# Where the order scatters, the run gathers and the histogram's loads are issued, in a one-core graph and expert layer

## The chip, the cores and the metric

The program runs on one core of one Trainium2 chip. The metric is device time in microseconds, from one launch. Three runs of the kernel before are shown; the profile is of a fourth execution.

## The reference, cut to what matters

The layer has a graph part, an attention mix and a mixture of experts. The change touches what prepares the graph part and the row statistics that the mix needs.

```python
xn = layernorm(x)                                  # x [6250, 256]
row, col = concat(src, loop), concat(dst, loop)    # 100,000 edges sorted by dst, and 6250 self loops
deg = segment_sum(1, col); dinv = rsqrt(deg); symw = dinv[row] * dinv[col]
for l in range(3):
    bases = xn_l @ Wb[l]; comb = xn_l @ Wc[l] + bc[l]
    agg = [mean, max, sum, sym-weighted sum over incoming edges of bases[row]]
    h = einsum(comb, agg) + bias                   # then batch norm and leaky relu
# mix: k and v of each head are layer-normalised, kv = sum over rows of k (x) v / N
# then experts: top 2 of 8, 256 -> 1024 -> 256
```

In this kernel the three layers' `xn @ Wb` and `xn @ Wc` are made in one pass, since each layer reads the same input.

## The kernel before, in words

The program is a row of stages, each a block in which the five engines run their own instruction streams and meet at its end. Between two blocks SyncE (SP) clears the semaphores of the stage.

**Histogram** (`phase_histogram`, L223). The degree of each node is counted by matmuls of one-hot rows. 800 edge columns are taken 16 at a time, 50 half-steps: GpSimd (POOL) makes a difference (L328), ScalarE (ACT) squares it and turns it into a one-hot (L413, L415), VectorE (DVE) makes the other one-hot (L355), TensorE (PE) multiplies 16 times (L428). Two buffers each. Behind the loop DVE works out the rank of each node by degree, one long chain (L360 to L400). SP issues all direct transfers: `dst`, `src` to `srcp_d`, the whole of `x` (6250 KB, L281), 20 node weights and biases (`load_node_weights`, L462), two paddings of `srcp_d`, then, after `s_pad` reaches 48, `runs_d` (L289): 100,352 rows of 48 neighbouring indices, written from DRAM to DRAM. Behind that stand the stores of `dinv` (L291, after ACT's root) and of `rank` (L293, after DVE's L394), and SP waits for both.

**Nodes** (`phase_nodes`, L479). 50 tiles of 125 nodes, software-pipelined in pairs by `pipelined` (L112): the first three pairs of DVE's steps are written out and hold the row statistics of later tiles, the rest is a loop. Per tile t: DVE normalises x (L601), PE transposes it (L795) and multiplies it by `wb`, the k and v columns of `wqkv`, and `wc` (L810, L815, L821); ACT copies the first product out (L761) and SP stores it to `tab_d` (L549), DVE adds the bias to k and v (L612), ACT squares (L769), DVE sums per head (L617), ACT takes the root, DVE the reciprocal (L624). DVE may not overwrite `kv` before POOL has scaled the tile two before (`s_nrm`). POOL's stream is one Python loop over t, L693 to L717:

```python
order scatter of tile t                     # L695, indirect DMA: 128 rows of 16 B to order_d by rank
wait s_rec >= t + 1                         # DVE's reciprocal of tile t
kn = k * gd (L704); vn = v * gd (L706)      # both scalings, then PE's kv sum (L786) may run
wait s_w0, s_wa; scatter w of tile t (L710) # combination weights to w_d by rank
v_sum += vn (L716)
```

POOL ends by waiting for all 50 order scatters. SP in this stage loads `dinv` and `rank` back (L534, L535), and stores `xn_d` (L539) and `tab_d` for each tile; DVE may not overwrite an `xn` buffer before its store has landed.

**Tables** (`phase_tables`, L850). SP loads `order_d` three times in three layouts: `raw`, `most_in` (contiguous pieces) and `by_tile` (L889: per partition 50 pieces of 16 B). All three must be in (`s_in` 48) before DVE takes `ids` and the first edge of each row, `start_i` (L922 to L924). POOL then gathers `runs` (L907): 50 indirect DMAs, each 128 rows of `runs_d`. DVE meanwhile does the counts and the valid mask (L925 to L969), then waits for the 50 gathers (L970), copies the half that belongs to the other 64 partitions to `away` (L974), SP swaps it (L892, L893), and DVE ends with distances and `idx` (L979 to L990).

**Graph, mix, route, experts, copy out** follow, and are not edited.

Of the kernel before, what the change touches and what calls it, by code (L numbers as in the profile page):

```python
# [11 lines left out]
FP32 = mybir.dt.float32  # L12
# [130 lines left out]
def build(nc, a, out):  # L143
# [42 lines left out]
    with top:  # L186
# [11 lines left out]
        with ExitStack() as early:  # L198
            kvbd = keep(early, "kvbd", [128, CH, 128])
            with ExitStack() as nodes:  # L200
# [4 lines left out]
                phase_nodes(nc, phase, a, d, ident, x_sb[0:P], kvbd, rank_t, node_row, nodew, s_w, s_bias)  # L205
            stats = keep(early, "bn_stats", [128, 2 * L, 3 + RT, 6])
            mixw = mix_weights(lambda name, shape: keep(early, name, shape))
            with ExitStack() as graph:
                tables = graph_tables(lambda name, shape, dt=FP32: keep(graph, f"g_{name}", shape, dt))
                phase_tables(nc, phase, d, ident, tables, ids, s_run)  # L210
                phase_graph(nc, phase, a, d, ident, x_mem, stats, tables, mixw)
# [11 lines left out]
def phase_histogram(nc, phase, a, d, ident, x_sb, rank_t, node_row, s_run, weights, s_w, s_bias):  # L223
# [3 lines left out]
    with phase("h", clear=True) as (c, sb, ps, sm):  # L227
# [48 lines left out]
        def _(sp):  # L276
# [4 lines left out]
            sp.dma_start(x_sb[:, :, :], a["x"].rearrange("(p t) c -> p t c", t=NT)).then_inc(s_x, 16)  # L281
            load_node_weights(sp, a, weights, s_w, s_bias)
# [120 lines left out]
        def _(act):  # L403
            act.wait_ge(s_gp, 9)
# [13 lines left out]
            nc.scalar.activation(deg[:, :], deg[:, :], ACT.Sqrt).then_inc(s_res, 1)  # L418

# [42 lines left out]
def load_node_weights(sp, a, weights, s_w, s_bias):  # L462

    wb, wc, wqkv, b_kv, ln_g, ln_b, kln, bc = weights
    for k in range(CH):
        sp.dma_start(wb[:, k], a["L0_gnn_Wb"][:, k * 128:(k + 1) * 128, :].rearrange("l p w -> p l w")).then_inc(s_w, 16)
        sp.dma_start(wc[:, k], a["L0_gnn_Wc"][:, k * 128:(k + 1) * 128, :].rearrange("l p w -> p l w")).then_inc(s_w, 16)
        sp.dma_start(wqkv[:, k], a["L0_mix_w_qkv"][k * 128:(k + 1) * 128, :]).then_inc(s_w, 16)
    sp.dma_start(b_kv[:, :], a["L0_mix_b_qkv"].rearrange("(o n) -> o n", o=1).to_broadcast([P, 3 * C])).then_inc(s_bias, 16)
    for j, n in enumerate("kv"):  # L470
        sp.dma_start(ln_g[:, j, :], a[f"L0_mix_{n}ln_g"].rearrange("(o n) -> o n", o=1).to_broadcast([128, HC])).then_inc(s_bias, 16)
        sp.dma_start(ln_b[:, j, :], a[f"L0_mix_{n}ln_b"].rearrange("(o n) -> o n", o=1).to_broadcast([128, HC])).then_inc(s_bias, 16)
    for j, n in enumerate("gb"):
        for q in range(4):
            sp.dma_start(kln[32 * q:32 * q + 32, j:j + 1], a[f"L0_mix_kln_{n}"].rearrange("(p o) -> p o", o=1)).then_inc(s_bias, 16)
    sp.dma_start(bc[:, :], a["L0_gnn_bc"].rearrange("(o l) n -> o (l n)", o=1).to_broadcast([P, TW])).then_inc(s_bias, 16)


def phase_nodes(nc, phase, a, d, ident, x_sb, kvbd, rank_t, node_row, weights, s_w, s_bias):  # L479
    KV = 2 * C  # L480
    G = 2 * HEADS
    PARTS = ((0, 10), (10, 24), (24, 37), (37, NT))
    wb, wc, wqkv, b_kv, ln_g, ln_b, kln, bc = weights
    with phase("n", clear=True) as (c, sb, ps, sm):
# [8 lines left out]
        v_all = sb("v_all", [128, CH, 128])  # L493
        mv = sb("mv", [P, NT, 2])
# [29 lines left out]
        s_w0, s_wa, s_rank, s_cw, s_acc, s_vs = (sm(n) for n in ("w0", "wa", "rank", "cw", "acc", "vs"))  # L524
# [6 lines left out]

        @block.sync
        def _(sp):
            sp.dma_start(dinv[:, :], d["dinv"][0:N].rearrange("(p t) -> p t", t=NT)).then_inc(s_din, 16)  # L534
            sp.dma_start(rank[:, :], d["rank"][0:N].rearrange("(p t) -> p t", t=NT)).then_inc(s_din, 16)  # L535

# [6 lines left out]
            def step(i, has):  # L543
                for b in range(2):
# [5 lines left out]
            pipelined(sp, None, NT // 2, 1, 1, 0, step)  # L550
# [5 lines left out]
        def _(dve):  # L556
# [68 lines left out]

            def weights(t, b, i, first):
# [29 lines left out]
            pipelined(dve, ch, NT // 2, 3, 1, 2 * 1, step)  # L656
# [28 lines left out]
        def _(pool):  # L685
# [4 lines left out]
            def heads(t2):  # L690
                return t2.rearrange("p (k q c) -> p k q c", k=CH, c=HC)

            for t in range(NT):  # L693
                b = t % 2
                nc.gpsimd.indirect_dma_start(  # L695
                    out=d["order"][:, :], out_offset=bass.IndirectOffsetOnAxis(ap=rank_t[:, t:t + 1], axis=0),
                    in_=node_row[:, t, :], in_offset=None).then_inc(s_order, 16)
# [6 lines left out]
                nc.gpsimd.tensor_tensor(heads(kn[:, b, :]), src[:, :, :, 0, :],  # L704
# [13 lines left out]
            pool.wait_ge(s_order, 16 * HIST_A)  # L718
# [4 lines left out]
        def _(act):  # L723
# [4 lines left out]

            root(0)
# [120 lines left out]
def phase_tables(nc, phase, d, ident, tables, ids, s_run):  # L850
# [1575 lines left out]
```

## Time and profile before

| | us |
|---|---|
| median of three runs | 3517.22 |
| lowest, highest | 3516.62, 3534.47 |
| the profiled execution's own time | 3525.12 |
| its span, first to last instruction | 3523.4 |
| histogram | 0 to 203 |
| nodes | 203 to 499 |
| tables | 499 to 594 |
| graph and all that follows | 594 to 3523 |

The stages follow one another, so what one of the first three ends earlier or later is what the end moves by, as long as the later stages stay as they are. The borders are read from the timeline: the first instruction of the next block on SP or DVE.

### The profile page before, as it was taken

What the parts mean: (1) busy time and instruction counts of PE and PEld (TensorE: products, weight loads), DVE (VectorE), ACT (ScalarE), POOL (GpSimd) and SP (SyncE); (2) the same over time, 40 slices, a digit from 0 to 9 for tenths busy, and PEclk for the clock granted to TensorE, in tenths of its full rate; (3) what the DMA queues carried; (4) which work ended last, traced back from release to release, by engine and by line L of the source; (5) the groups of instructions that cost most, each with busy time, mean ns of one, the idle gap of its engine ahead of it and who ended that gap; (6) DMA issues with size and microseconds to landing.
All of it is one profiled execution on the core that took longest, in us unless ns stands there. A gap on an engine that the chain in (4) does not pass through costs nothing. (4 is left out here: it accounts for less than half of the span.)

```text
span 3523.4 us, 50260 instructions
## 1 busy us (share of the span) xinstructions
PE 2866.5 (81%) x11230; PEld 1872.3 (53%) x11231; DVE 2151.8 (61%) x3946; ACT 1246.4 (35%) x3556; POOL 1862.1 (53%) x1896
## 2 busy tenths in 40 slices
PE   5249951778888899999999966998725999999995
PEld 4225530444445555555555535887403666666664
DVE  9757752667777888889988882445622333333332
ACT  7314420334343444444433413664311222222221
POOL 6218865777777777777777614553372111111111
PEclk8669975889999999999999987997667999999998
DMA  5923323455555556665665526444143222222223
GB/s 150 172 45 91 95 56 72 136 139 159 152 151 140 162 152 176 169 168 165 173 168 158 149 86 198 147 144 154 36 150 90 33 33 33 33 33 33 33 33 92
DMA packets 306293, 401.60 MB, mean 114 GB/s; under 512 B 173242, under 2 KB 231374, under 8 KB 305855
## 3 DMA queue, kind: packets, MB, share of 16 engines
q0 software_dynamic: 102016, 257.25, 28.4%
q1 hardware_dynamic: 196524, 119.88, 13.7%
q10 hardware_dynamic: 7712, 24.04, 1.9%
q14 instruction: 30, 0.25, 0.0%
q8 instruction: 11, 0.18, 0.0%
HBM read 298.20 MB, written 117.99 MB: 118 GB/s over the span
## 5 line engine op out<-in xcount | busy, mean ns | idle before, releaser
L1146 POOL DMA_INDIRECT e_g<-tab_d,e_ib_fix x684 | 718.0, 1050 | 225.1 <-issue 214.2
L1472 PE MATMUL e_p_s<-e_g,e_dg 128*128 128x384 f32 x1888 | 692.3, 514 | 131.2 <-ACT e_dg L1394 105.0
L1472 PEld LDWEIGHTS e_p_s<-e_g,e_dg 128*128 128x128 f32 x1888 | 370.0, 200 | 385.5 <-ACT e_dg L1394 133.6
L2241 POOL DMA_INDIRECT x_d<-f_ys,f_node x100 | 155.1, 1551 | 675.7 <-DVE f_ys L2353 668.5
L1291 DVE TENSOR_TENSOR x_mem<-x_mem,e_g 128x384 f32<-128x384 f32 x744 | 364.5, 549 | 132.0 <-DMA e_g<-tab_d,e_ib 130.3
L1258 DVE TENSOR_TENSOR x_mem<-e_p_w,x_mem 128x1024 f32<-128x1024 f32 x312 | 361.6, 1212 | 72.9 <-ACT x_mem L1446 68.8
L1394 ACT ACTIVATE e_dg<-e_dg,e_g 128x64 f32<-128x64 f32 x948 | 251.2, 336 | 417.9 <-DMA e_g<-tab_d,e_ib 239.4
L2262 PE MATMUL f_p_h<-w,f_xt 128*128 x800 | 361.5, 595 | 8.3 <-issue 8.3
L1483 PE MATMUL e_p_c<-x_mem,e_pick 128*128 128x512 f32 x728 | 331.5, 595 | 2.5 <-DVE x_mem L1258 2.5
L1146 POOL DMA_INDIRECT e_g<-tab_d,e_ib x264 | 273.5, 1036 | 105.3 <-issue 61.2
L1388 ACT ACTIVATE e_dg<-e_e,g_valid 128x64 f32<-128x64 f32 x948 | 250.6, 336 | 92.2 <-PE e_p_s L1472 38.9
L2283 PE MATMUL f_p_y<-x_mem,f_ht 128*128 x1200 | 275.7, 379 | 1.5 <-DVE f_ht L2343 1.5
L2372 DVE TENSOR_TENSOR f_hs<-f_p_h,b 128x512 f32<-128x512 f32 x200 | 138.1, 690 | 194.2 <-PE f_p_h L2262 194.2
L2283 PEld LDWEIGHTS f_p_y<-x_mem,f_ht 128*128 128x128 f32 x1200 | 220.2, 190 | 27.5 <-issue 1.7
L2262 PEld LDWEIGHTS f_p_h<-w,f_xt 128*128 128x128 f32 x800 | 144.9, 191 | 153.0 <-issue 153.0
L1483 PEld LDWEIGHTS e_p_c<-x_mem,e_pick 128*128 128x128 f32 x728 | 138.7, 191 | 152.3 <-issue 129.1
L2350 DVE CAST f_node<-f_meta 128x1 int32<-128x1 f32 x100 | 15.4, 154 | 297.7 <-PE f_p_y L2283 297.7
L2311 ACT ACTIVATE f_xt<-f_p_x 128x256 f32<-128x256 f32 x101 | 38.8, 384 | 410.0 <-PE f_p_x L2253 410.0
L1488 PE MATMUL e_p_z<-x_mem,e_pick 128*128 128x256 f32 x728 | 174.1, 379 | 0.0
L1488 PEld LDWEIGHTS e_p_z<-x_mem,e_pick 128*128 128x128 f32 x728 | 138.3, 190 | 63.1 <-issue 48.5
L2315 ACT ACTIVATE f_ht<-f_p_t 128x512 f32<-128x512 f32 x100 | 59.8, 598 | 269.7 <-PE f_p_t L2272 269.7
L1270 DVE TENSOR_TENSOR x_mem<-x_mem 128x512 f32<-128x512 f32 x234 | 148.6, 689 | 2.7
(429 smaller groups left out, 4809.8 us busy)
## 6 DMA issues: line engine op xcount, KB each, us to landing
ht_d<-e_ht ACTq DMA_DIRECT2D x53, 384.0 KB, 3.6
m_ht<-ht_d SPq DMA_DIRECT2D x50, 384.0 KB, 3.3
runs_d<-srcp_d SPq DMA_DIRECT2D x1, 18816.0 KB, 133.6
xg_d<-m_blank POOLq DMA_DIRECT2D x26, 516.0 KB, 17.3
f_xin<-xg_d SPq DMA_DIRECT2D x101, 129.0 KB, 2.1
e_g<-tab_d,e_ib_fix POOLq DMA_INDIRECT x684, 3.2
e_swap<-x_mem SPq DMA_DIRECT2D x50, 192.0 KB
tab_d<-n_rows SPq DMA_DIRECT2D x50, 188.0 KB
```

The lines of the kernel that those rows point to most:

```text
L1146: nc.gpsimd.indirect_dma_start(out=g[:, j, q, :], out_offset=None, in_=d["tab"][:, :], in_offset=bass.IndirectOffsetOnAxis(ap=column, axis ...
L1258: last = v.tensor_tensor(prod[:, b, l], w[:, l * HW:(l + 1) * HW].rearrange("p (h k) -> p h k", k=BASES).unsqueeze(3).to_broadcast([128, H ...
L1270: last = v.tensor_tensor(by_k[:, rows, 0:2 * HC], by_k[:, rows, 0:2 * HC], by_k[:, rows, 2 * HC:], ALU.add)
L1291: last = v.tensor_tensor(acc[:, q, :], one[:, q, :], two[:, q, :], ALU.max)
L1388: nc.scalar.activation(dg[:, scale_of(j), q, 0:NG], e2[:, :], ACT.Copy, scale=valid[:, bass.ds(column, 1)]).then_inc(s_valid, 1)
L1394: nc.scalar.activation(dg[:, scale_of(j), q, NG:128], dg[:, scale_of(j), q, 0:NG], ACT.Copy, scale=g[:, j, q, TW:TW + 1]).then_inc(s_dg[j], 1)
L1472: last = nc.tensor.matmul(p_s[q][:, 0:TW], dg[:, scale_of(j), q, :], g[:, j, q, 0:TW], start=j == 0, stop=False)
L1483: nc.tensor.matmul(p_c[:, :], by, prod[:, b, 1:L, :, k, :], start=b == 0 and k == 0, stop=b == 2 and k == terms[-1])
L1488: last = nc.tensor.matmul(p_z[:, 0:C], by, prod[:, b, 0, :, k, :], start=b == 0 and k == 0, stop=b == 2 and k == terms[-1])
L2241: nc.gpsimd.indirect_dma_start(out=d["x2"][:, :], out_offset=bass.IndirectOffsetOnAxis(ap=node[:, b:b + 1], axis=0), in_=ys[:, b, :], in_o ...
L2262: last = nc.tensor.matmul(p_h[b][q][:, :], xt[:, b, k * 128:(k + 1) * 128], w1[:, k, bass.ds(e * HID + q * 512, 512)], start=k == 0, stop= ...
L2283: last = nc.tensor.matmul(p_y[:, 0:C], ht[:, k * 128:(k + 1) * 128], (w2_lo[:, k] if k < W2_LO else w2_hi[:, k - W2_LO])[:, bass.ds(e * C, ...
```

## The change

- Histogram: the load of `x` and `load_node_weights` are issued by ACT, ahead of ACT's first wait, and no longer by SP. The stores of `dinv` and `rank` and the waits for them go to the end of ACT's stream. SP keeps `dst`, `srcp_d`, the paddings and `runs_d`.
- Nodes: the reloads of `dinv` and `rank` are issued by ACT. POOL issues two order scatters per tile in tiles 0 to 24, none after. At pair 13 (`TILED`, tiles 26 and 27), now a step written out between two loops, SP waits for all 50 scatters and loads `by_tile`, and DVE reads `ids` and `start_i` from it at the end of that step. POOL waits for `runs_d` and `start_i` at tile 26 and makes the 50 run gathers in tiles 26 to 49, two per tile and three in two of them, ahead of each tile's scalings. It ends by waiting for the gathers.
- Tables: `by_tile` and the gathers are gone from it, `runs` lives in the memory of `idx`, DVE starts with the copies to `away`, and the wait is for `s_in` 32. The tables' memory is taken ahead of the node stage.
- The two scalings are the same instructions on the same engine before and after; only a helper is written out.

```diff
@@ phase_histogram, sync
-            sp.dma_start(x_sb[:, :, :], a["x"].rearrange("(p t) c -> p t c", t=NT)).then_inc(s_x, 16)
-            load_node_weights(sp, a, weights, s_w, s_bias)
...
-            sp.wait_ge(s_res, 1)
-            sp.dma_start(d["dinv"].rearrange("(a b) -> a b", b=128), deg[:, :]).then_inc(s_store, 16)
-            sp.wait_ge(s_rank, 1)
-            sp.dma_start(d["rank"].rearrange("(a b) -> a b", b=128), rank_i[:, :]).then_inc(s_store, 16)
-            sp.wait_ge(s_store, 32)
-            sp.wait_ge(s_x, 16)
@@ phase_histogram, scalar
+            act.dma_start(x_sb[:, :, :], a["x"].rearrange("(p t) c -> p t c", t=NT)).then_inc(s_x, 16)
+            load_node_weights(act, a, weights, s_w, s_bias)
             act.wait_ge(s_gp, 9)
...
             nc.scalar.activation(deg[:, :], deg[:, :], ACT.Sqrt).then_inc(s_res, 1)
+            act.wait_ge(s_res, 1)
+            act.dma_start(d["dinv"].rearrange("(a b) -> a b", b=128), deg[:, :]).then_inc(s_store, 16)
+            act.wait_ge(s_rank, 1)
+            act.dma_start(d["rank"].rearrange("(a b) -> a b", b=128), rank_i[:, :]).then_inc(s_store, 16)
+            act.wait_ge(s_store, 32)
+            act.wait_ge(s_x, 16)
@@ phase_nodes, sync
             def step(i, has):
+                if isinstance(i, int) and i == TILED:
+                    sp.wait_ge(s_order, 16 * HIST_A)
+                    sp.dma_start(by_tile[:, :, :], d["order"].rearrange("(t p) c -> p t c", p=128)).then_inc(s_tile, 16)
                 for b in range(2):
@@ phase_nodes, vector
+            def order_read():
+                dve.wait_ge(s_tile, 16)
+                nc.vector.tensor_copy(ids[:, :], by_tile[:, :, 3])
+                ch.link(nc.vector.tensor_scalar(start_t[:, :], by_tile[:, :, 1], float(E), None, ALU.min))
+                nc.vector.tensor_copy(start_i[:, :], start_t[:, :]).then_inc(s_start, 1)
...
+                if isinstance(i, int) and i == TILED:
+                    order_read()
@@ phase_nodes, gpsimd
-                nc.gpsimd.indirect_dma_start(
-                    out=d["order"][:, :], out_offset=bass.IndirectOffsetOnAxis(ap=rank_t[:, t:t + 1], axis=0),
-                    in_=node_row[:, t, :], in_offset=None).then_inc(s_order, 16)
+                for k in (2 * t, 2 * t + 1):
+                    if k < HIST_A:
+                        nc.gpsimd.indirect_dma_start(
+                            out=d["order"][:, :], out_offset=bass.IndirectOffsetOnAxis(ap=rank_t[:, k:k + 1], axis=0),
+                            in_=node_row[:, k, :], in_offset=None).then_inc(s_order, 16)
+                if t == 2 * TILED:
+                    pool.wait_ge(s_run, 16)
+                    pool.wait_ge(s_start, 1)
+                for k in range(RT):
+                    if k * (NT - 2 * TILED) // RT == t - 2 * TILED:
+                        nc.gpsimd.indirect_dma_start(
+                            out=runs[:, k, :], out_offset=None, in_=d["runs"][:, :],
+                            in_offset=bass.IndirectOffsetOnAxis(ap=start_i[:, k:k + 1], axis=0)).then_inc(s_runs, 16)
                 pool.wait_ge(s_rec, t + 1)
...
-            pool.wait_ge(s_order, 16 * HIST_A)
+            pool.wait_ge(s_runs, 16 * RT)
@@ phase_nodes, scalar
+            act.dma_start(dinv[:, :], d["dinv"][0:N].rearrange("(p t) -> p t", t=NT)).then_inc(s_din, 16)
+            act.dma_start(rank[:, :], d["rank"][0:N].rearrange("(p t) -> p t", t=NT)).then_inc(s_din, 16)
             root(0)
@@ phase_tables
-            sp.dma_start(by_tile[:, :, :], d["order"].rearrange("(t p) c -> p t c", p=128)).then_inc(s_in, 16)
-            sp.wait_ge(s_in, 48)
+            sp.wait_ge(s_in, 32)
...
-            for t in range(RT):
-                nc.gpsimd.indirect_dma_start(
-                    out=runs[:, t, :], out_offset=None, in_=d["runs"][:, :],
-                    in_offset=bass.IndirectOffsetOnAxis(ap=start_i[:, t:t + 1], axis=0)).then_inc(s_runs, 16)
-            pool.wait_ge(s_runs, 16 * RT)
```

## Rows read from the trace of the kernel before

**Rows 1.** Busy time by stage: each stretch, its length, then the engines in the order of the head line.
```profile
core 0: us, PE busy (x) PEld busy (x) DVE busy (x) ACT busy (x) POOL busy (x), PEclk, DMA share, GB/s
0.00:203.00 203.00, 73.61 (x810) 63.37 (x811) 146.35 (x92) 93.47 (x104) 81.26 (x68) 0.69 0.83 145
203.00:274.00 71.00, 48.17 (x135) 26.34 (x136) 52.13 (x152) 17.45 (x58) 25.84 (x31) 0.79 0.19 50
274.00:490.00 216.00, 211.25 (x772) 124.51 (x770) 152.13 (x298) 89.59 (x297) 179.43 (x219) 1.00 0.35 92
...
499.00:594.00 95.00, 0.89 (x4) 0.53 (x4) 26.96 (x55) 0.00 (x0) 51.40 (x55) 0.50 0.15 23
```

**Rows 2.** Timeline of ScalarE and VectorE in the histogram: first table load, rank done.
```profile
10.10 1.28 ACT L413 ACT_TABLE_LOAD   x1 [9.97 <-POOL h_diff L328]
...
156.53 0.22 DVE L394 CAST h_rank_i<-h_rank 50x128 int32<-50x128 f32 x1
```

**Rows 3.** SyncE's DMA issues in the histogram: start us, us held by the issue.
```profile
1.95 0.46 SPq L281 DMA_DIRECT2D x_mem<-in_x  x1
...
4.22 37.96 SPq L466 DMA_DIRECT2D node_wb<-in_L_gnn_Wb  x1
42.22 11.80 SPq L467 DMA_DIRECT2D node_wc<-in_L_gnn_Wc  x1
...
62.99 0.32 SPq L476 DMA_DIRECT2D node_bc<-in_L_gnn_bc  x1
...
67.41 0.64 SPq L289 DMA_DIRECT2D runs_d<-srcp_d  x1
124.46 74.04 SPq L291 DMA_DIRECT2D dinv_d<-h_deg  x1
198.54 0.33 SPq L293 DMA_DIRECT2D rank_d<-h_rank_i  x1
203.26 0.26 SPq L534 DMA_DIRECT2D n_dinv<-dinv_d  x1
```

**Rows 4.** Timeline of TensorE in the node stage: first matmuls of two tiles running.
```profile
382.87 0.61 PE L786 MATMUL n_p_kv<-n_vn,n_kn 125*128 125x129 f32 x4
...
387.83 0.61 PE L786 MATMUL n_p_kv<-n_vn,n_kn 125*128 125x129 f32 x4
```

**Rows 5.** Groups by line, 274 to 490 us: count, busy us, mean ns, idle before and releaser.
```profile
L704 POOL TENSOR_TENSOR n_kn<-n_kv,n_gd 125x256 f32<-125x256 f32 x44 | 26.9, 611 | 20.2 <-issue 19.2 <-DVE n_gd L624 1.0
```

**Rows 6.** Timeline of GpSimd, tiles 5 and 6 of the node stage.
```profile
267.95 0.99 POOL L695 DMA_INDIRECT order_d<-node_row,rank_t  x1 [0.17 <-issue]
...
272.55 1.00 POOL L695 DMA_INDIRECT order_d<-node_row,rank_t  x1 [0.17 <-issue]
```

**Rows 7.** Timeline of the tables stage, VectorE, with the idle time before and its releaser.
```profile
506.20 0.20 DVE L922 COPY ids<-s_by_tile 128x50 f32<-128x50 f32 x1 [6.50 <-DMA s_by_tile<-order_d]
...
517.46 2.66 DVE L969 TENSOR_TENSOR s_take<-g_valid,s_not_own 128x2400 f32<-128x2400 f32 x1
...
575.94 1.59 DVE L974 COPY s_away<-s_runs 64x1200 int32<-64x1200 int32 x2 [55.82 <-DMA s_runs<-runs_d,s_start_i]
...
582.39 2.82 DVE L979 TENSOR_TENSOR s_edge<-s_here,g_own 64x1200 f32<-64x1200 int32 x2 [2.02 <-DMA s_here<-s_away]
...
588.28 4.42 DVE L989 TENSOR_TENSOR g_idx<-s_take,g_own 128x2400 int32<-128x2400 f32 x1
```

**Rows 8.** Groups by line, 507 to 574 us: the run gathers.
```profile
L907 POOL DMA_INDIRECT s_runs<-runs_d,s_start_i x50 | 50.7, 1015 | 22.3 <-issue 14.9 <-DVE s_start_i L924 7.4
```

**Rows 9.** Busy time of 820 to 840 and 840 to 860 us, in the graph stage.
```profile
840.00:860.00 20.00, 13.94 (x42) 7.42 (x40) 9.81 (x25) 4.04 (x16) 15.52 (x17) 1.00 0.44 122
```

**Rows 10.** DMA queues from 10 to 40 us: packets, MB, share of 16 engines.
```profile
q1 hardware_dynamic: 75, 3.84, 29.6%
q0 software_dynamic: 66, 0.21, 1.7%
```

**Rows 11.** DMA issues from 60 to 205 us: count, KB each, us from issue to landing.
```profile
runs_d<-srcp_d SPq DMA_DIRECT2D x1, 18816.0 KB, 133.6
```

More of the change, by code:

```diff
@@ L199, in build @@
             kvbd = keep(early, "kvbd", [128, CH, 128])
+            tables = graph_tables(lambda name, shape, dt=FP32: keep(early, f"g_{name}", shape, dt))
             with ExitStack() as nodes:
@@ L204, in build @@
                 phase_histogram(nc, phase, a, d, ident, x_sb[0:P], rank_t, node_row, s_run, nodew, s_w, s_bias)
[L205 removed]
+                phase_nodes(nc, phase, a, d, ident, x_sb[0:P], kvbd, rank_t, node_row, nodew, s_w, s_bias, tables, ids, s_run)
             stats = keep(early, "bn_stats", [128, 2 * L, 3 + RT, 6])
             mixw = mix_weights(lambda name, shape: keep(early, name, shape))
[L208 to L211, printed above, removed]
+            phase_tables(nc, phase, d, ident, tables)
+            phase_graph(nc, phase, a, d, ident, x_mem, stats, tables, mixw)
             phase_mix(nc, phase, a, d, ident, x_sb, kvbd, stats, xst, ids, mixw)
@@ L493, in phase_nodes @@
         v_all = sb("v_all", [128, CH, 128])
+        by_tile = sb("by_tile", [128, RT, 4])
+        start_t = sb("start_t", [128, RT])
+        start_i = sb("start_i", [128, RT], I32)
+        runs = tables["idx"][:, 0:RT * SLOTS].rearrange("p (t s) -> p t s", s=SLOTS)
         mv = sb("mv", [P, NT, 2])
@@ L523, in phase_nodes @@
         s_cp, s_cr, s_rec = (sm(n) for n in ("cp", "cr", "rec"))
-        s_w0, s_wa, s_rank, s_cw, s_acc, s_vs = (sm(n) for n in ("w0", "wa", "rank", "cw", "acc", "vs"))
+        s_w0, s_wa, s_rank, s_cw, s_acc, s_vs, s_tile, s_start = (sm(n) for n in
+            ("w0", "wa", "rank", "cw", "acc", "vs", "tile", "start"))
+        s_runs = sm("runs", swdge=True)
         s_ww = [sm(f"ww{b}", swdge=True) for b in range(2)]
@@ L530, in phase_nodes, with parted, at, turn @@
         tab = d["tab"][0:N, :].rearrange("(p t) w -> p t w", t=NT)
+        def parted(eng, chain, head, per, body):
+            def at(i):
+                return lambda b, k: 0 <= 2 * i + b + k < NT
+            def turn(first, last):
+                with eng.Fori(first, last) as i:
+                    if chain:
+                        with chain.loop(i, first, per):
+                            body(i, lambda b, k: True)
+                    else:
+                        body(i, lambda b, k: True)
+                if chain:
+                    chain.looped(last - first, per)
+            for i in range(head):
+                body(i, at(i))
+            turn(head, TILED)
+            body(TILED, at(TILED))
+            turn(TILED + 1, NT // 2 - 1)
+            body(NT // 2 - 1, at(NT // 2 - 1))
         @block.sync
         def _(sp):
-            sp.dma_start(dinv[:, :], d["dinv"][0:N].rearrange("(p t) -> p t", t=NT)).then_inc(s_din, 16)
-            sp.dma_start(rank[:, :], d["rank"][0:N].rearrange("(p t) -> p t", t=NT)).then_inc(s_din, 16)
             def store_xn(t, b):
@@ L856, in phase_tables @@
         most = sb("most", [SETS, 1])
-        by_tile = sb("by_tile", [128, RT, 4])
         slot_i = sb("slot_i", [128, COLS], I32)
@@ L879, in phase_tables @@
         p_row = ps("p_row")
-        s_in, s_dve, s_gp, s_tr, s_two, s_start, s_table, s_away, s_here = (sm(n) for n in
-            ("in", "dve", "gp", "tr", "two", "start", "table", "away", "here"))
-        s_runs = sm("runs", swdge=True)
+        s_in, s_dve, s_gp, s_tr, s_two, s_table, s_away, s_here = (sm(n) for n in
+            ("in", "dve", "gp", "tr", "two", "table", "away", "here"))
+        runs = idx[:, 0:RT * SLOTS].rearrange("p (t s) -> p t s", s=SLOTS)
         block = c.enter_context(nc.Block())
@@ L915, in _ @@
             v = nc.vector
+            by_slot = runs[:, :, :].rearrange("p t (k s) -> p t k s", s=2)
+            halves = (slice(0, NG), slice(NG, 128))
+            for o in range(2):
+                v.tensor_copy(away[halves[o]], by_slot[halves[o], :, :, 1 - o]).then_inc(s_away, 1)
             v.memset(one[:, :], 1.0)
@@ L969, in _ @@
             ch.link(v.tensor_tensor(takes, each[:, :, 0:CHUNKS], not_own[:, 0:CHUNKS].unsqueeze(1).to_broadcast([128, GROUPS, CHUNKS]), ALU.mult))
-            dve.wait_ge(s_runs, 16 * RT)
-            by_slot = runs[:, :, :].rearrange("p t (k s) -> p t k s", s=2)
-            halves = (slice(0, NG), slice(NG, 128))
-            for o in range(2):
-                v.tensor_copy(away[halves[o]], by_slot[halves[o], :, :, 1 - o]).then_inc(s_away, 1)
             def distance(o, parity, source):
```

42 lines of the change are left out of this document (17 added, 25 removed).

## The prediction, made before the change was run

> **What bounds the kernel now.** I read the busy time by stage first, since the stages follow one another and the graph and the experts behind them are not edited. The three edited stages take 594 us of 3523 [rows 1]. The node stage from 274 us on has TensorE busy 211 of 216 us at clock 1.00; the tables stage has VectorE busy 27 and GpSimd 51 of 95 us; the histogram has no engine busy to its end.
>
> The histogram has two parts. The 50 half-steps run until 122 us and the rank chain of VectorE until 156.8 [rows 2]. The next block starts at 203.3, because the store of dinv was held in its issue for 74 us behind the runs_d write on SP's queue, and the store of rank could only follow at 198.5 [rows 3]. That is 41.7 us in which nothing computes. The runs_d write itself was late: SP was held 38.0 and 11.8 us in two weight loads behind the load of x, and came to runs_d at 67.4 us [rows 3].
>
> In the node stage the period of a tile is 4.96 us, from one kv sum to the next [rows 4]. GpSimd looks as bound as TensorE, 179 of 216 us, but its scaling L704 stood idle 20.2 us over 44 tiles [rows 5]. Where it did not wait, from order scatter to order scatter, its cycle was 4.60 us [rows 6]. So TensorE sets the pace, and GpSimd has 0.36 us per tile to spare. That is the number that decides the second edit.
>
> In the tables stage VectorE waits 6.5 us for by_tile, 55.8 us for the gathers and 2.0 us for the swap [rows 7]. The gathers bound it.
>
> **Tables: what is removed.** Without by_tile the wait of 6.5 us shrinks to that for two loads of long pieces issued ahead of it; between 0 and 4.1 us is saved (4.1 would leave 2.4 us, near the 2.0 us for which the swap was waited for), and I take 2.8, nearer the upper end, since by_tile was issued last and alone has pieces of 16 B. The ops between 506.20 and the start of the counts, 0.5 us, go too. The wait of 55.8 us goes [rows 7]. The two copies to away, 1.6 us, move into the wait for the loads, and the swap, then issued some 13 us before it is needed, no longer costs its 2.0 us. Sum: 2.8 + 0.5 + 55.8 + 1.6 + 2.0 = **62.7 us saved** (60 to 64). Nothing there takes over: the counts end, as before, 11.3 us after the first of these ops, and the distances follow.
>
> **Nodes: what comes in.** An order scatter costs GpSimd 1.00 us of work [rows 6] and, next to another indirect DMA, 0.30 us of gap (14.9 us over 49 [rows 8]): 1.30. A gather costs (50.7 + 14.9)/50 = 1.31, of which two were stretched beside VectorE; I take 1.28. A tile without either is 4.60 - 1.30 = 3.30 us. So a tile with two of either needs 5.88 us, and GpSimd becomes the bound: the spare 0.36 us hides a quarter of one operation. From tile 6 on, which starts at about 274 us, GpSimd has 44 tiles, 36 scatters (tiles 7 to 24) and 50 gathers: 44 x 3.30 + 36 x 1.30 + 50 x 1.28 = 256 us, against 216 [rows 1]: 40 us more. The scatters added in tiles 0 to 4 fall in idle time, in a stretch where GpSimd is busy 26 of 71 us [rows 1]; those of tiles 5 and 6 start it 1.6 us later. The queues passed: on SP the wait for the scatters holds the stores of tiles 26 and 27. It is reached about when the last scatter is issued; by_tile then took up to 6.5 us to come in [rows 7], the store of xn for tile 27 stands behind it on the same queue, and VectorE's normalise of tile 29 waits for that store. With GpSimd the bound, VectorE has slack, and I take 2.5 us for it (0 to 8). ACT's two reloads of 0.3 us lie beside the statistics of VectorE and cost nothing; if ACT came late, the first root would. The three small operations of VectorE at tile 27 are 0.6 us, and it idles 64 us over 44 tiles [rows 1], 1.5 us each. Sum: **44 us lost** (36, if there is no stall and each of the 86 operations costs 0.07 us less; 50 with the stall of 8).
>
> TensorE would then idle 0.9 us in 5.9. A stretch of the graph stage with TensorE busy 13.9 of 20 us kept clock 1.00, the 2.4 GHz level [rows 9], so I charge nothing for the clock.
>
> **Histogram: what moves.** ACT now issues x and the 20 weight loads before its first activation. On SP they took from 1.95 to 63.3 us, nearly all of it held in two issues while x came in [rows 3]. The sequence behind x is the same, so I expect ACT to be held as SP was. ACT makes one of the two one-hots of each half-step, so the loop then starts when ACT comes free. x starts 1.1 us earlier, but shares its engines with dst and what follows on SP. From 10 to 40 us queue 1 moved 75 packets of 51.2 KB each, 3.84 MB, and queue 0 moved 66 in the same time with only 1.7% of the engines' time [rows 10]: about one small packet passes per row of x. So dst, 125 rows, will come in at a row per row of x, late as well, and x is slowed by small packets only. I take 65 us for ACT coming free (62 to 75). The first table load stood at 10.1 [rows 2], so everything to the rank shifts by 54.9 us: rank at 156.8 + 54.9 = 211.7, where its store was issued at 198.5 before. ACT's queue is empty then and runs_d is on another, so nothing holds it. **13.2 us lost** (10 to 23), a loss: the late start of the loop takes more than the 41.7 us of idle time that the moved stores give.
>
> The Trainium skill, "DMA: Bandwidth & Descriptors", section "Issuing engines are not separate DMA queues", says that issuing from several engines only saves the sequencer's time to initiate a DMA, which is usually small. Here it was 38 us for one [rows 3]; by the rule ACT would lose nothing, and the time would be that of rival A.
>
> **The sum.** 13.2 + 44 - 62.7 = -5.5 us. Against the profiled execution, 3525.1 us of its own (span 3523.4 and 1.7 around it), this gives 3519.6. That execution lies 7.9 above the median of the runs shown, so for the median I say 3517.2 - 5.5 = **3511.7 us**. The ends of the terms give -18 to +13 together: 3499 to 3530.
>
> **Rivals.**
>
> A. ACT is not held: its queue takes all loads at 0.3 to 0.7 us each, as SP's did where it was not held. Then ACT starts at about 12 us, the rank is ready near 158 and the block ends near 163: 41 us gained less what SP's own queue still blocks. runs_d would start near 10 and take its 134 us [rows 11] plus some of x, until 145 to 190, and the stores of the first tiles of xn stand behind it. That gives 14 to 41 us gained. With 62.7 - 44 = 18.7 from the other two parts, it is 3457 to 3485. For it: it is another queue, and what held SP is seen only there. Against: nothing in the rows says that ACT's queue is deeper. 0.16.
>
> B. Slower: x is starved. If runs_d starts early and takes as much of the engines that carry x as x itself, x takes some 50 us more. ACT comes free near 105 instead of 65 and the histogram loses 53 us in place of 13: total 53 - 18.7 = +34. It decides from 23 us more for x on (slower by over 0.5%); from 6 us on the change is a loss. Against: one small packet per row of x, 1.7% of engine time [rows 10]. For: the 74 us in which dinv stood behind runs_d show what that write can hold [rows 3], though within one queue. 3535 to 3552, 0.13.
>
> C. A milder form of B: dst comes in early, runs_d starts near 15 us, and each row of x lets a group of short rows through. The small packets of queue 0 had 3.2 KB each [rows 10], as much as 17 rows of runs_d; 100,352 rows in 134 us [rows 11] on 16 engines are 0.021 us each, so a group is 0.36 us per row of x, 25 rows on each of five engines (125 rows; 29.6% of 16 engines is about five [rows 10]): 9 us more, 3521 us. The Trainium skill, same page, section "Queues, rings and completion order", states that an engine drains a whole packet, typically 9 to 17 descriptors, from one ring before it turns to the next. I give this case 0.14.
>
> D. The title's "both scalings on GpSimd" does nothing: the first of them stands on GpSimd in the rows of before [rows 5], and the other beside it in the code. This holds in all cases.
>
> **How the numbers follow.** The main case has 0.57. About 0.5%, 17.6 us, is what a measurement of this kernel can tell from no change: below 3499.6 is faster, above 3534.8 slower. Faster: A with 0.16 and 0.07 of the main case's lower end, 0.23. Slower: most of B, 0.12, and 0.02 of the rest, 0.14. Same: 0.63. The range leaves out the lower half of A and the upper half of B: 3468 to 3541.
>
> **What the profile after would show.** Step 1: ACT's DMA issues, one of them held over 30 us, its first table load near 65 us, ACT and TensorE idle until then, the next block near 216 us. Step 2: a tile period near 5.9 us, GpSimd without idle time, TensorE with gaps at clock 1.00. Step 3: one longer period near tile 27. Step 4: the tables stage near 32 us. A is right if the table load stands near 12 us; B if the issues end after 90 us. I am wrong in the node stage if the period stays near 5 us, or if it is over 6.5 because landings of the w scatters are slowed by the gathers in front of them on the queue.

## The result, and the profile after

The changed kernel takes 3535.1 us (median of 20 runs, 3530.1 to 3542.7); the kernel before, run beside it, 3519.6 (20 runs). The ratio is 1.0043, interval 1.0034 to 1.0051. I had said 5.5 us faster; it is 15.5 us slower. The two profiled executions stand closer: 3530.1 against 3525.1, 5.0 us. The one of the kernel before is 5.5 us above its median, the one of the kernel after 5.0 below, the lowest of its twenty. That the profiles differ by 5.0 and the medians by 15.5 has to be explained too.

The timeline of ScalarE's queue of the kernel after (start, us held by the issue) holds the loads in place of [rows 3]:

```profile
0.85 0.58 ACTq L395 DMA_DIRECT2D x_mem<-in_x  x1
...
2.46 13.11 ACTq L467 DMA_DIRECT2D node_wqkv<-in_L_mix_w_qkv  x1
15.60 17.59 ACTq L465 DMA_DIRECT2D node_wb<-in_L_gnn_Wb  x1
33.22 21.58 ACTq L466 DMA_DIRECT2D node_wc<-in_L_gnn_Wc  x1
...
59.87 10.24 ACTq L474 DMA_DIRECT2D node_kln<-in_L_mix_kln_g  x4
70.14 8.65 ACTq L474 DMA_DIRECT2D node_kln<-in_L_mix_kln_b  x4
...
79.28 1.28 ACT L406 ACT_TABLE_LOAD   x1 [79.15 <-issue]
...
193.66 0.29 ACTq L413 DMA_DIRECT2D dinv_d<-h_deg  x1
225.98 0.28 ACTq L415 DMA_DIRECT2D rank_d<-h_rank_i  x1
229.29 0.26 ACTq L772 DMA_DIRECT2D n_dinv<-dinv_d  x1
```

ScalarE waited for nothing but its own issues until 79.2 us. Three of them were held 52 us in all by x, then the eight loads of `kln`, the two small vectors of a layer norm that are loaded four times each (128 pieces of 4 bytes in each group of four), took another 18.9 us, where they took 3.6 us on SP in the kernel before. The stores of `dinv` and `rank`, which [rows 3] show held to 198.5, go out at once now, and the next block starts 3.6 us after the rank is ready at 225.7, where it was 46.7 [rows 2, 3]. So the stores gave 43.2 us, the late start took 69.2, and the next block starts at 229.3 in place of 203.3: 26.0 us lost. In the timelines of VectorE and SP, the arrival of dst and the runs write:

```profile
57.39 0.58 DVE L335 TENSOR_SCALAR h_hi_i<-h_dst 125x800 int32<-125x800 int32 x1 [54.93 <-DMA h_dst<-in_dst]
...
57.93 0.63 SPq L286 DMA_DIRECT2D runs_d<-srcp_d  x1
```

dst came in at 57 us, with the last of x, and the write of `runs_d` (the runs write from here on) was issued at 57.9, 2 us before the `kln` loads.

The node stage, GpSimd's timeline in the first half (against [rows 6]), and the windows of 50 us and of the tables stage (against [rows 1]; columns as there):

```profile
302.43 0.63 POOL L749 TENSOR_TENSOR n_vn<-n_kv,n_gd 125x256 f32<-125x256 f32 x1
303.26 1.23 POOL L753 DMA_INDIRECT w_d<-n_wv,n_rank  x1 [0.20 <-issue]
...
305.37 0.99 POOL L730 DMA_INDIRECT order_d<-node_row,rank_t  x1 [0.17 <-issue]
306.66 0.96 POOL L730 DMA_INDIRECT order_d<-node_row,rank_t  x1 [0.30 <-issue]
...
308.22 0.65 POOL L749 TENSOR_TENSOR n_vn<-n_kv,n_gd 125x256 f32<-125x256 f32 x1
```

```profile
350.00:400.00 50.00, 43.88 (x159) 25.57 (x158) 28.58 (x60) 17.57 (x61) 43.75 (x51) 1.00 0.29 81
...
558.00:598.00 40.00, 2.85 (x8) 1.04 (x7) 30.89 (x71) 0.00 (x0) 2.62 (x7) 0.50 0.09 24
```

From one vn to the next are 5.79 us, and GpSimd waits for no other engine: only the gaps at its own indirect DMAs are left, 0.17 to 0.30 us. TensorE, busy 211 of 216 us in [rows 1], is busy 43.9 of 50, its clock 1.00 in this window (0.95 from 500 to 550 us). At tile 26 GpSimd waits 3.8 us for the order. That wait on GpSimd, and the tables stage on VectorE, in the timeline:

```profile
417.33 1.01 POOL L738 DMA_INDIRECT g_idx<-runs_d,n_start_i  x1 [3.79 <-DVE n_start_i L658]
...
567.83 1.59 DVE L952 COPY s_away<-g_idx 64x1200 int32<-64x1200 int32 x2 [2.46 <-PEq L180]
...
592.28 4.41 DVE L1017 TENSOR_TENSOR g_idx<-s_take,g_own 128x2400 int32<-128x2400 f32 x1
```

Against [rows 7], the waits of 55.8 and 2.0 us are gone, and 1.0 us (for `most_in`) is left of the 6.5. Stage by stage the profiled pair gives: histogram +26.0 (predicted +13.2), nodes 338.5 in place of 296.1, +42.4 (+44), tables 30.2 in place of 94.6, -64.5 before rounding (-62.7), and +1.1 in all that follows, which is not edited.

### The profile page after: what moved, and what is told of

It is laid out like the page before. It is cut to its first block and busy times, and to the rows that moved or that the text cites. A ratio compares the mean times of both kernels' runs of the same rounds, so it can differ in the third digit from the quotient of the medians.

```text
span 3528.4 us, 50236 instructions
## 1 busy us (share of the span) xinstructions
PE 2880.8 (82%) x11230; PEld 1877.9 (53%) x11231; DVE 2137.1 (61%) x3946; ACT 1242.9 (35%) x3556; POOL 1862.3 (53%) x1896
## 5 line engine op out<-in xcount | busy, mean ns | idle before, releaser
L427 PE MATMUL h_p_cnt<-h_one_lo,h_one_hi 125*50 125x128 bf16 x800 | 72.4, 262 | 119.0 <-ACT h_one_hi L408 82.6
```

## The experiments

The fourteen profiles, by their milestones. "Free" is ScalarE's first table load, "next" the first instruction of the node stage, "g_idx" the cast that ends the tables stage (L988 or its like, 587.9 us before), "rest" the span less that; the ratio is to the kernel before on the same chip. Kernels with the same letter ran on one chip.

| kernel | free | next | g_idx | rest | ratio (95%) |
|---|---|---|---|---|---|
| before | 10.1 | 203.3 | 587.9 | 2935.5 | |
| after | 79.3 | 229.3 | 591.9 | 2936.5 | 1.0043 (1.0034-1.0051) |
| hist_before, a | 10.3 | 195.1 | 561.9 | 2955.0 | 0.9946 (0.9929-0.9963) |
| hist_only, a | 83.3 | 233.3 | 621.0 | 2952.3 | 1.0102 (1.0079-1.0125) |
| runs_late, a | 64.1 | 214.1 | 579.5 | 2949.9 | 0.9993 (0.9980-1.0006) |
| runs_on_act, a | 10.2 | 164.5 | 530.1 | 2950.6 | 0.9847 (0.9822-0.9873) |
| after_again, b | 80.2 | 231.1 | 595.6 | 2931.7 | 1.0042 (1.0030-1.0054) |
| before_again, b | 10.0 | 191.9 | 577.2 | 2942.0 | 1.0001 (0.9985-1.0017) |
| dst_first, b | 76.0 | 226.0 | 592.1 | 2941.1 | 1.0027 (1.0014-1.0041) |
| vn_on_dve, b | 10.3 | 164.9 | 513.2 | 2939.1 | 0.9810 (0.9789-0.9831) |
| x_last, c | 28.7 | 178.8 | 543.3 | 2949.9 | 0.9913 (0.9897-0.9929) |
| best, c | 30.4 | 180.4 | 526.8 | 2948.9 | 0.9876 (0.9857-0.9895) |
| runs_on_act_only, c | 10.2 | 163.9 | 549.4 | 2950.9 | 0.9917 (0.9897-0.9937) |
| small_first, d | 16.0 | 169.6 | 514.7 | 2938.3 | 0.9832 (0.9815-0.9849) |

The rest is the same code in all of them and spreads over 23 us, 10 of them on one chip (b). So milestones, not spans, say what an edit of the first three stages did.

### The two halves alone

The changed kernel with the histogram of before (`hist_before`), and the kernel before with the histogram of the change (`hist_only`): the function of one file set into the other, the reloads of the node stage as in the file that holds them. The lines of this and the later cuts of code end behind their first arguments.

```diff
 hist_before: @@ phase_histogram (hist_only: the same lines the other way, in the kernel before)
-            act.dma_start(x_sb[:, :, :], a["x"]
-            load_node_weights(act, a, weights, s_w, s_bias)
-            act.dma_start(d["dinv"]
-            act.dma_start(d["rank"]
+            sp.dma_start(x_sb[:, :, :], a["x"]
+            load_node_weights(sp, a, weights, s_w, s_bias)
+            sp.dma_start(d["dinv"]
+            sp.dma_start(d["rank"]
```

> The change without its histogram part: x and weights stay on SP's queue, the dinv and rank stores too. If the loss sits in the histogram as the two profiles say (next block at 203.3 before, 229.3 after), this kernel is the kernel before with nodes +42.4 and tables -64.5: 22.1 us faster, ratio 0.994 to the kernel before; next block near 203, graph starting near 572. Rival: the histogram costs more in most executions than in the one profiled (medians stand 15.5 us apart, profiles 5.0), then this kernel shows the same -22 and the histogram alone shows +36. Second rival: the node stage costs more than the profile showed, then this one gains only about 12 us (ratio 0.9965).

> The kernel before with the histogram part alone. By the profiles +26.0 us (ratio 1.0074), ScalarE's table load near 79 us, next block near 229 us. If the 10 us by which the medians stand further apart than the profiles lie in the histogram: +36 (1.010). By the prediction's own term (13.2 us) 1.0038, table load near 65.

By their ratios, hist_before is 19 us faster and hist_only 36 us slower; together 17 us, where the whole change gives 15. The change is a loss of 36 (28 to 44) in the histogram and a gain of 19 (13 to 25) in the other two stages. So the rival holds that puts 36 us, and not 26, on the histogram; the next block of hist_only, 38.2 us behind that of hist_before on the same chip, agrees. Why the pair of profiles showed only 26 is in before_again, below.

### What holds ScalarE

`runs_late` lets SP wait for x and the weights before the runs write; `dst_first` lets dst land before x is issued, so that the runs write starts early instead.

```diff
 runs_late: @@ phase_histogram, sync
             sp.wait_ge(s_pad, 48)
+            sp.wait_ge(s_x, 16)
+            sp.wait_ge(s_w, 96)
+            sp.wait_ge(s_bias, 224)
             sp.dma_start(d["runs"]
 dst_first: @@ phase_histogram, scalar
+            act.wait_ge(s_dst, 16)
             act.dma_start(x_sb[:, :, :], a["x"]
```

> The changed kernel, with SP waiting for x and all weight loads to land before it issues the runs write. Theory: the kln loads were held 18.9 us on ScalarE (59.9 to 78.8) because the runs write, issued at 57.9, takes the engines; without it beside them they go at the 1.8 us each group took on SP before. ScalarE comes free at 60 to 64 us, next block near 213, ratio to the changed kernel 0.9955 (16 us less), to the kernel before about 0.9997. Rival: they are held by what is left of x and the weights on the queue itself; then ScalarE comes free at 76 to 80 us and the time is that of the changed kernel. Late runs write: it would land near 140 us, before the gathers of xn need it.

> The changed kernel, with ScalarE waiting for dst to land (about 6 us) before it issues x. srcp and the two pads then stand early as well and the runs write is issued near 10 to 15 us, beside x. It tells the prediction's two rivals apart with the condition that they name. Rival B (the runs write takes as much of x's engines as x itself): ScalarE comes free near 105 us or later, next block at 255 or later, 26 us and more over the changed kernel. Rival C (a group of 17 short rows for each long row of x, 9 us in all): ScalarE free near 6 + 79 + 9 - 19 = 75 if the kln loads no longer fall beside it, else near 94. Theory (the kln loads are held because the runs write stands beside them, whenever it does): 79 + 6 to 79 + 15 us, so 85 to 94, next block at 235 to 245, ratio to the kernel before 1.006 to 1.009.

ScalarE's queue of runs_late, from its timeline:

```profile
59.83 1.86 ACTq L477 DMA_DIRECT2D node_kln<-in_L_mix_kln_g  x4
61.72 1.86 ACTq L477 DMA_DIRECT2D node_kln<-in_L_mix_kln_b  x4
63.61 0.35 ACTq L478 DMA_DIRECT2D node_bc<-in_L_gnn_bc  x1
64.05 1.28 ACT L409 ACT_TABLE_LOAD   x1 [63.92 <-issue]
```

Without the runs write beside them the eight loads cost 3.7 us and not 18.9, and ScalarE is free at 64.05, within 1 us of the 65 that I had taken. The theory held: 15 us of ScalarE's 79 are the runs write beside the `kln` loads. In dst_first the runs write goes out at 7.5 us, beside x from the start. Its queues from 10 to 40 us (packets, MB, share), and ScalarE's issues:

```profile
q1 hardware_dynamic: 17417, 3.34, 81.8%
q10 hardware_dynamic: 643, 4.34, 35.9%
```

```profile
37.09 19.64 ACTq L467 DMA_DIRECT2D node_wc<-in_L_gnn_Wc  x1
...
61.57 6.78 ACTq L475 DMA_DIRECT2D node_kln<-in_L_mix_kln_g  x4
68.39 6.61 ACTq L475 DMA_DIRECT2D node_kln<-in_L_mix_kln_b  x4
...
76.00 1.28 ACT L407 ACT_TABLE_LOAD   x1 [75.87 <-issue]
```

q10 is ScalarE's queue, x and the weight loads behind it, and q1 is SP's with the runs write. 17,417 short packets passed in 30 us, and ScalarE's queue moved 4.34 MB meanwhile, where x alone on q1 of before moved 3.84 [rows 10]. Not all of the 4.34 is x: of the 643 packets in the trace 75 are rows of x, as many as in [rows 10], 3.84 MB, and the rest are pieces of the weights. The last issue held by x ended at 56.7, 50.4 us after x was issued; in the kernel after it was 54.0. So the runs write takes nothing from x, and both rivals that let it fall. The Trainium skill, "DMA: Bandwidth & Descriptors", section "Queues, rings and completion order", says that an engine drains a packet of some 9 to 17 descriptors from one ring before it turns to the next. That queues take turns shows in the kernel after, where from 20 to 30 us the queue with dst passed 25 packets and the queue with x 25. The 9 us on x that rival C had worked out from rows did not come. Its other number, ScalarE free at 75, is near the measured 76.0, but by luck: it had the `kln` loads out of the way, and they were held. My own expectation missed as well, 85 to 94 us: the `kln` loads took 13.4 us and not 18.9, and x, issued 5.5 us later than in the kernel after, held the issues only 1.9 us longer (to 56.7 in place of 54.8).

### The same loads on the same queue, in another order

`x_last` issues the 20 loads first and x behind them. `small_first` also holds the runs write back until they have landed, and moves vn as `vn_on_dve` does, below.

```diff
 x_last: @@ phase_histogram, scalar
-            act.dma_start(x_sb[:, :, :], a["x"]
             load_node_weights(act, a, weights, s_w, s_bias)
+            act.dma_start(x_sb[:, :, :], a["x"]
 small_first: the same, and @@ phase_histogram, sync
             sp.wait_ge(s_pad, 48)
+            sp.wait_ge(s_w, 96)
+            sp.wait_ge(s_bias, 224)
             sp.dma_start(d["runs"]
```

> The changed kernel, with ScalarE issuing the 20 weight loads first and x last. Theory: an issue is held by what already stands in its own queue, so the same loads on the same queue hold nobody if the large one stands at the end. The 20 loads take 0.3 to 0.6 us each, ScalarE comes free at 10 to 14 us, dst lands before x starts, the loop starts at 11 to 15 us, next block at 160 to 168; against the changed kernel 63 to 70 us less, ratio to the kernel before 0.983 to 0.987 (runs_on_act, the same end by another way, gave 0.9847). Rival: the kln loads and the other broadcast loads are slow by themselves (short pieces), then ScalarE comes free at 25 to 35 us and 15 to 20 us of the gain are missing. Second rival: an issue of x after 20 loads is itself held until they have landed; then the same.

> x last on ScalarE's queue, vn on VectorE, and the runs write on SP held back until the weight loads have landed. x_last came free at 28.6 us, 16 of it in the eight kln loads (7.7 and 8.3 us), which took 1.9 and 1.9 where the runs write was not yet under way (runs_late). Theory: the short pieces of the kln loads are what the runs write holds up; with it out of the way they take 3.7 us again, the ln loads lose their 3.6 too, ScalarE comes free at 13 to 16 us, next block at 163 to 166, 13 to 15 us less than the kernel with x last and vn moved (0.9876): ratio to the kernel before 0.981 to 0.985, as vn_on_dve gave. Rival: the kln loads are slow because many small loads stand in the queue ahead of them, and the runs write has no part in it; then ScalarE comes free at 28 us again and nothing is gained (ratio 0.9876).

ScalarE's timeline of x_last, then of small_first:

```profile
0.85 0.44 ACTq L465 DMA_DIRECT2D node_wb<-in_L_gnn_Wb  x1
...
11.74 7.70 ACTq L474 DMA_DIRECT2D node_kln<-in_L_mix_kln_g  x4
19.47 8.26 ACTq L474 DMA_DIRECT2D node_kln<-in_L_mix_kln_b  x4
...
28.16 0.48 ACTq L396 DMA_DIRECT2D x_mem<-in_x  x1
28.73 1.28 ACT L406 ACT_TABLE_LOAD   x1 [28.60 <-issue]
```

```profile
11.11 2.12 ACTq L476 DMA_DIRECT2D node_kln<-in_L_mix_kln_g  x4
13.26 1.86 ACTq L476 DMA_DIRECT2D node_kln<-in_L_mix_kln_b  x4
15.14 0.35 ACTq L477 DMA_DIRECT2D node_bc<-in_L_gnn_bc  x1
15.52 0.35 ACTq L398 DMA_DIRECT2D x_mem<-in_x  x1
15.97 1.28 ACT L408 ACT_TABLE_LOAD   x1 [15.83 <-issue]
```

Two lines in another order bring the next block from 229 to 179 us, and turn 1.0043 into 0.9913. The theory was right that x behind the loads holds nobody, and missed ScalarE's release by 15 us. The rival's numbers came true (25 to 35 us), but not its reason, that such loads are slow by themselves: they are slow beside the runs write (issued at 9.65), as small_first shows, where they cost 4.0 us. small_first has the ratio that was expected (0.9832), but its next block is at 169.6, not 163 to 166, as the store of rank now takes 7.0 us to the next block (162.66 to 169.61), with the runs write still on its way until 175. It takes 3.3 in x_last (175.44 to 178.76), where the write lands at 176.4.

### The runs write on the other queue

`runs_on_act` leaves x, weights and both stores on SP, and gives ScalarE the runs write alone; `runs_on_act_only` is that histogram with the node and tables stages of before.

```diff
@@ phase_histogram, sync
-            sp.wait_ge(s_pad, 48)
-            sp.dma_start(d["runs"]
+            sp.dma_start(x_sb[:, :, :], a["x"]
+            load_node_weights(sp, a, weights, s_w, s_bias)
+            sp.dma_start(d["dinv"]
+            sp.dma_start(d["rank"]
@@ phase_histogram, scalar
-            act.dma_start(x_sb[:, :, :], a["x"]
-            load_node_weights(act, a, weights, s_w, s_bias)
+            act.wait_ge(s_pad, 48)
+            act.dma_start(d["runs"]
...
-            act.dma_start(d["dinv"]
-            act.dma_start(d["rank"]
@@ phase_nodes (runs_on_act)
-            act.dma_start(dinv[:, :], d["dinv"]
-            act.dma_start(rank[:, :], d["rank"]
+            sp.dma_start(dinv[:, :], d["dinv"]
+            sp.dma_start(rank[:, :], d["rank"]
```

> Nodes and tables parts of the change, histogram with the roles of the queues turned round: x, weights and both stores stay on SP, and the runs write alone goes to ScalarE's queue, issued once srcp stands. Theory: what the histogram wanted was a queue without the runs write for the two stores, not a queue for x. The loop starts near 12 us as before, rank at about 157 us, its store is not held, next block near 161: 42 us less than before there, so 42 + 22 = 64 us less than the kernel before, 3455 us, ratio 0.982. Rival 1: the runs write slows x and dst when both run from the start (prediction's B and C): dst lands late, the loop starts late, next block later than 175. Rival 2: ScalarE is held in the issue of the runs write while x fills the engines, then its first table load comes tens of us late and the gain of 42 goes by that much. Rival 3: the stores wait for the shared engines and not for the queue; then they take over 20 us each again.

> The kernel before with the histogram of runs_on_act and its own node and tables stages. Theory: block after the histogram at 162 to 165 us in place of 192 to 203; the node stage as before; so 28 to 39 us less than the kernel before, ratio 0.989 to 0.992. Rival: the runs write, still under way until about 181 us, holds back the node stage's first stores (its order scatters and the store of xn) and part of the gain is given back: ratio above 0.993.

Timelines of runs_on_act, first SP's DMA issues, then ScalarE's:

```profile
19.07 24.65 SPq L465 DMA_DIRECT2D node_wb<-in_L_gnn_Wb  x1
...
125.25 0.29 SPq L287 DMA_DIRECT2D dinv_d<-h_deg  x1
157.57 0.28 SPq L289 DMA_DIRECT2D rank_d<-h_rank_i  x1
164.49 0.26 SPq L561 DMA_DIRECT2D n_dinv<-dinv_d  x1
...
7.39 0.70 ACTq L402 DMA_DIRECT2D runs_d<-srcp_d  x1
10.22 1.28 ACT L412 ACT_TABLE_LOAD   x1 [10.07 <-POOL h_diff L324]
```

SP is held as before, and it hurts nobody, because SP has nothing else to do until 125 us. The two stores are not held, though the runs write runs beside them until 181 us (173.5 us to land). None of the three rivals came true. The gain was 54 us and not 64: against a block at 192 to 195, where two other profiles of that histogram have it, 164.5 is 27 to 31 us less and not 39. runs_on_act_only came as expected, 0.9917: 29 us, that of the histogram alone.

### The node stage

`vn_on_dve` is runs_on_act with one of the two scalings on VectorE; `best` is x_last with the same. Not shown are the waits on `s_pool` that VectorE and TensorE then need, since the two scalings are no longer made one behind the other.

```diff
@@ phase_nodes, gpsimd
-                nc.gpsimd.tensor_tensor(vn[:, b, :, 0:128]
@@ phase_nodes, vector, behind the reciprocal
+                dve.wait_ge(s_rec, t + 1)
+                dve.wait_ge(s_kva, t - 1)
+                dve.wait_ge(s_acc, t - 1)
+                nc.vector.tensor_tensor(vn[:, b, :, 0:128]
```

> The kernel with the runs write on ScalarE's queue, and with one of the two scalings (vn) moved from GpSimd to VectorE. Theory: GpSimd binds the node stage at 5.81 us per tile since the gathers and scatters came in; vn is 0.64 us of that, VectorE has 21 of 50 us idle, so the period falls to about 5.2 us and TensorE's 4.96 is nearly reached: 44 tiles by 0.64 are 28 us less in the node stage, less for the first and last tiles, so 20 to 28 us less than the kernel without this step (3482): 3454 to 3462. Rival 1: the period is set by the chain between engines (kv to gv to scale to matmul), then nothing moves. Rival 2: VectorE and GpSimd slow each other down, and less than 10 us are gained.

> x last on ScalarE's queue and vn on VectorE, together. Theory: the two add up, since one acts before the node stage and one within it: 27 us less than x last alone, about 3455 on a chip where the kernel before takes 3522, ratio 0.979 to 0.982, as vn_on_dve gave (0.981). Rival: x still being under way when the loop runs slows the rest of the histogram; ratio above 0.985.

GpSimd's timeline of vn_on_dve, and its window of 350 to 400 us:

```profile
303.70 0.99 POOL L743 DMA_INDIRECT order_d<-node_row,rank_t  x1 [0.17 <-issue]
...
308.98 0.99 POOL L743 DMA_INDIRECT order_d<-node_row,rank_t  x1 [0.17 <-issue]
...
350.29 1.01 POOL L751 DMA_INDIRECT g_idx<-runs_d,n_start_i  x1 [6.93 <-DVE n_start_i L671]
```

```profile
350.00:400.00 50.00, 47.33 (x162) 26.90 (x161) 33.75 (x74) 18.49 (x63) 42.93 (x47) 0.97 0.35 93
```

The cycle falls from 5.8 to 5.28 us, TensorE's busy time rises from 43.9 to 47.3 of 50 us. From the next block to the first copy of the tables stage are 323.5 us against 341.4 in runs_on_act (164.5 to 505.8 there), 17.9 less, and 321.5 against 340.1 in best and x_last, 18.6 less. I expected 20 to 28: 0.53 us per tile came off and not 0.64. Even 44 tiles by 0.53 are 23. GpSimd's wait at tile 26 is 6.9 us here against 3.8 in runs_on_act, but it is 5.6 and 5.9 in best and x_last, which differ by the same 18, so what took the rest is open. That GpSimd sets the pace before vn is moved is shown; by the whole time best missed its expectation (0.9876, not 0.979 to 0.982): the x_last that it rests on came out 15 us later than I had thought, and the medians of the two stand 13.5 us apart, not 18.6.

### Both kernels once more

> The changed kernel once more, unchanged, for a second profile of it. In its first pair of profiles it was 5.0 us longer than the kernel before, by the medians 15.5. Theory: the 10 us in question lie behind the three edited stages, in the graph and expert stages that are the same in both kernels and that differed by 1.1 us in the first pair but by 15 to 19 us between chips; then ScalarE's table load stands again at 79 to 83 us, next block at 229 to 233, g_idx at 592 to 596, and what follows differs from 2936 by more than these do. Rival: the hold of ScalarE varies from execution to execution by 10 us or more.

> The kernel before once more, for a profile of it on this chip: same edited stages as in the first profile (ScalarE's table load at 10.1, next block at 195 to 203, g_idx at 580 to 588), and the rest 2935 or, if chips differ by the 16 us by which the medians of before differ, 2950.

The second profile of the kernel before, SP's timeline:

```profile
67.90 0.65 SPq L289 DMA_DIRECT2D runs_d<-srcp_d  x1
124.40 62.76 SPq L291 DMA_DIRECT2D dinv_d<-h_deg  x1
187.21 0.33 SPq L293 DMA_DIRECT2D rank_d<-h_rank_i  x1
191.93 0.26 SPq L534 DMA_DIRECT2D n_dinv<-dinv_d  x1
```

The store of dinv was held 62.8 us here and 65.6 in hist_before, which has the same histogram, where [rows 3] have 74.0. The runs write landed after 121.8 and 124.5 us, 133.6 in [rows 11]. So the profile on which I worked had the next block 8 to 11 us later than two others, and against a block at 192 to 195 the loss in the histogram is 34 to 37 us. Within one chip it is 38.2 us (hist_only less hist_before) and 39.1 (this pair). That agrees with the 36 (28 to 44) of hist_only's ratio. The milestones of after_again came as expected, and ScalarE's hold hardly varies (79.3 and 80.2 us). But the theory stated with it, that the 10 us lie behind the edited stages, is at most half of it. In the first pair 5.5 of the 10 are the profiled execution above its median in the kernel before, and the late store of dinv is more than enough for them. The other 5.0 are the profiled execution of the kernel after, the lowest of its twenty; after_again's, too, is the lowest of its eleven, 8.4 us below their median, and where these lie is not shown. In the pair of chip b the histogram costs 39.1 us and the nodes and tables give 20.8, together +18.4; the rest is 10.3 shorter after than before, so that these spans differ by 8.0, where the medians differ by 14.8.

## Why the prediction was wrong, step by step

**The failed step** is the histogram's term, 13.2 us lost with bounds of 10 to 23. It measured 26.0 in the profiled pair and 36 (28 to 44) by hist_only's ratio; with 36 in its place the sum is 36 + 44 - 62.7 = +17 against +15.5. Two sizes were off in it.

- "The sequence behind x is the same, so I expect ACT to be held as SP was", 65 us. The hold behind x was right (to 59.9 us). But SP had issued the runs write after all these loads, and in the change the loads are ScalarE's and SP issues it as soon as srcp and its paddings are in: at 57.9, beside the eight `kln` loads. ScalarE came free at 79.3, 14 us later than the 65, and at 64.05 once the runs write is kept away. I had said that dst would come in with the last of x, and with it the moment at which SP reaches the runs write, and did not ask which loads would then stand beside it.
- "its store was issued at 198.5 before" took one execution for the kernel. The hold ends 2.5 us before the 18.8 MB write lands, in all three profiles of this histogram, and that is 8 to 11 us earlier in the two others.

**Right:** dst late (57 us, with 25 of its packets beside 25 of x from 20 to 30 us), the next block's distance from ScalarE's release (150.0 us, 216 - 65 = 151 predicted), stores not held, nodes +42.4 for +44 with GpSimd bound at 5.8 us (5.88), one stall (3.8 us for 2.5), tables 64.5 for 62.7, the clock kept but for 0.95 from 500 to 550 us, scalings unchanged (rival D). The stall's way was only in part the predicted one: VectorE did wait for a store of xn behind by_tile, 1.2 us, but GpSimd's 3.8 us at tile 26 were a wait for `start_i`, which the sum had not priced.

**Rivals:** A, ScalarE not held, is refuted for this order of loads (79 us), and nearly true for another (16 us in small_first). B gave 3535 to 3552, and the median is 3535.1, but that is luck, the mechanism was another: x was not starved in the change, nor in dst_first, which has B's condition. C's 3521 has its condition in dst_first too and is refuted with it. "Issuing engines are not separate DMA queues", a section of the Trainium skill's "DMA: Bandwidth & Descriptors", calls the time that issuing takes usually small. The trace disagrees where a large transfer stands ahead in the same queue (79 us of ScalarE), and agrees where it stands behind (0.4 to 0.6 us for each of the first five issues in x_last).

**Open:** why the eight `kln` loads of 4-byte pieces take 9 to 22 us when the runs write is under way, and why the landing of that write varies by 12 us in the kernel before. That the unedited rest differs by 10 us between after_again and before_again, on one chip, was not traced either.

## What to carry to other kernels

The long holds here, 12 to 74 us for one issue, stood behind a large transfer in the same queue: put the large transfer last, or on an engine that nobody waits for. When issues move to another engine, work out anew what each transfer that stayed behind now runs beside; here the one that stayed, started 10 us earlier, cost 15 us. And take a second profile before a term rests on the moment at which a large write lands.

Work moved beside other work costs what it takes on the engine that binds: the gathers and scatters cost 42 us on GpSimd to save 64, and 18 of the 42 came back with one multiplication moved off it. The kernel with the lowest ratio, vn_on_dve, stands at 0.981 (0.979 to 0.983) of the kernel before; small_first, at 0.983 (0.982 to 0.985), cannot be told from it.

## What the runs showed of the hardware that was not expected

- A DRAM write of 100,352 short rows does not slow a load of long rows beside it: 75 rows of x, 3.84 MB, in 30 us with it and without. It does slow loads of 4-byte pieces, from 1.8 us to between 3.1 and 11.2 for four of them, on whichever of the two queues either stands (6.08 and 5.57 on SP in runs_on_act, 11.16 and 11.18 on ScalarE in hist_only).
- A small store beside that write, on another queue, leads to the next block 7.0 us after its issue in place of 3.3; behind it on one queue it is held 63 to 74 us.
- The sum of the queues' shares was 118% of the 16 engines in dst_first from 10 to 40 us: the packets' times overlap, and a share does not say how much room is left.
